# The combine of a routed feed-forward: gathers from slots against scattered rows and plain loads

### What does this kernel compute?

```python
def _L0_ffn_ref(hidden_states, gate_w, gate_b, w1, w3, w2):
    x = hidden_states.reshape(T, D)                      # T = 16 * 512, D = 128
    logits = x @ gate_w + gate_b
    probs = jax.nn.softmax(logits.astype(jnp.float32), axis=-1)
    top_w, top_idx = jax.lax.top_k(probs, TOP_K)         # TOP_K = 2
    top_w = top_w / jnp.sum(top_w, axis=-1, keepdims=True)
    combine = jnp.zeros((T, NUM_EXPERTS), jnp.float32)
    combine = combine.at[jnp.arange(T)[:, None], top_idx].set(top_w)
    h = jax.nn.silu(jnp.einsum('td,edf->tef', x, w1)) * jnp.einsum('td,edf->tef', x, w3)
    out_e = jnp.einsum('tef,efd->ted', h, w2)
    out = jnp.einsum('ted,te->td', out_e, combine)
    return out.reshape(B, S, D)

x = _layernorm(x + attention(x))                         # kept as x1
x = _layernorm(x + _L0_ffn_ref(x, gate_w, gate_b, w1, w3, w2))
```

### Which lines change?

Each row of x1, and so each slot of `x_slots`, is four columns wider: the token's row number (from 1; padding slots hold zero), its first expert, and its two weights. A block reads these beside its rows, and seven small operations of VectorE make of them, for each slot, a row of `y_rows` and a weight. ScalarE applies the weight as it copies the block's result out of PSUM. GpSimd scatters each block's result into `y_rows`, which holds a list in order of token for each token's first expert, another for its second, and spare rows for padding. The combine then loads both lists with plain DMAs, and VectorE adds them to x1 a whole group at a time. The scatters of the second chunk's x1 rows are issued one to a block step, among the scatters of results, instead of all ahead. `rest` becomes a part of `arena`, and further uses of x1, `weight` and `y_stored` are adapted to this.

```diff
@@ -57,7 +57,11 @@
 CG = 4
-ZERO_COLS = 8 * D
+ROW_COL, FIRST_COL, WEIGHT_COL = D, D + 1, D + 2
+XC = WEIGHT_COL + TOP_K
+ZERO_COLS = 8 * XC
 ROUTING_SLOTS = {0: (0,), 1: (1, 2), 2: (3, 4), 3: (5, 6), 4: (7, 8), 6: (10,), 8: (12,), 9: (13,), 10: (14,)}
@@ -148,13 +152,18 @@
-        self.x_slots, self.y_slots = (
-            [nc.dram_tensor(f"{name}{c}", [n * P, D], F32, kind="Internal").ap() for c, n in enumerate(self.blocks)]
-            for name in ("x_slots", "y_slots"))
+        self.x_slots = [nc.dram_tensor(f"x_slots{c}", [n * P, XC], F32, kind="Internal").ap() for c, n in enumerate(self.blocks)]
+        self.second = self.tiles * P + 1
+        self.y_rows = nc.dram_tensor("y_rows", [3 * self.second + 2 * P, D], F32, kind="Internal").ap()
+        self.row_i = sb("row_i", [P, self.tiles], I32)
+        self.spare_i = sb("spare_i", [P, 2], I32)
+        self.spare = sb("spare", [P, 2])
         self.iota_i = sb("iota_i", [P, E], I32)
         self.rank = sb("rank", [P, E])
-        self.block_i = sb("block_i", [1, wide_b], I32)
-        self.block_no = sb("block_no", [1, wide_b])
+        self.block_i = sb("block_i", [P, wide_b], I32)
+        self.block_no = sb("block_no", [P, wide_b])
         self.earlier = sb("earlier", [P, P], BF16)
@@ -163,11 +172,10 @@
-        self.weight = [sb(f"weight{k}", [P, self.tiles]) for k in range(TOP_K)]
...
-        self.block_e = sb("block_e", [1, wide_b])
+        self.block_e = sb("block_e", [P, self.n_blocks])
@@ -222,6 +230,8 @@
         pool.iota(self.block_i[:], [[1, max(self.blocks)]], base=0, channel_multiplier=0).then_inc(self.iota_made, 1)
+        pool.iota(self.row_i[:], [[P, self.tiles]], base=1, channel_multiplier=1).then_inc(self.iota_made, 1)
+        pool.iota(self.spare_i[:], [[P, 2]], base=2 * self.second, channel_multiplier=1).then_inc(self.iota_made, 1)
         pool.memset(self.earlier[:], 1.0).then_inc(self.made, 1)
@@ -285,7 +295,9 @@
             if c == 0:
-                dve.wait_ge(self.iota_made, 2)
+                dve.wait_ge(self.iota_made, 4)
+                link(v.tensor_copy(self.x1[:, :, ROW_COL], self.row_i[:]))
+                link(v.tensor_copy(self.spare[:], self.spare_i[:]))
                 link(v.tensor_copy(self.rank[:], self.iota_i[:]))
@@ -302,6 +314,7 @@
         elif stage == 4:
+            link(v.tensor_scalar(self.x1[:, t0:t0 + n, FIRST_COL], first_rank, -1.0, float(E), ALU.mult, ALU.add))
             link(v.tensor_tensor(one_hot1, ranks, per_tile(first_rank), ALU.is_equal))
@@ -316,8 +329,8 @@
             link(v.reciprocal(inverse, total))
-            link(v.tensor_tensor(self.weight[0][:, t0:t0 + n], prob1, inverse, ALU.mult))
-            link(v.tensor_tensor(self.weight[1][:, t0:t0 + n], prob2, inverse, ALU.mult))
+            link(v.tensor_tensor(self.x1[:, t0:t0 + n, WEIGHT_COL + 0], prob1, inverse, ALU.mult))
+            link(v.tensor_tensor(self.x1[:, t0:t0 + n, WEIGHT_COL + 1], prob2, inverse, ALU.mult))
         elif stage == 9:
@@ -345,11 +358,11 @@
-            e_of, by = self.block_e[:, 0:nb], self.block_no[:, 0:nb]
-            link(v.tensor_scalar(e_of, by, ends[0:1, 0:1], None, ALU.is_ge))
+            e_of, by = self.block_e[:, self.first_block[c]:self.first_block[c] + nb], self.block_no[:, 0:nb]
+            link(v.tensor_scalar(e_of, by, ends[:, 0:1], None, ALU.is_ge))
...
-                link(v.scalar_tensor_tensor(out=e_of, in0=by, scalar=ends[0:1, e:e + 1], in1=e_of, op0=ALU.is_ge, op1=ALU.add))
-            v.tensor_scalar(self.w_offset[:, self.first_block[c]:self.first_block[c] + nb], e_of, float(FF), None,
+                link(v.scalar_tensor_tensor(out=e_of, in0=by, scalar=ends[:, e:e + 1], in1=e_of, op0=ALU.is_ge, op1=ALU.add))
+            v.tensor_scalar(self.w_offset[:, self.first_block[c]:self.first_block[c] + nb], e_of[0:1, :], float(FF), None,
@@ -550,7 +563,7 @@
-                    sp.dma_start(x1[:, bass.ds(NT * t.batch(-2), NT), :], x1_now[:]).then_inc(x1_kept, 16)
+                    sp.dma_start(x1[:, bass.ds(NT * t.batch(-2), NT), 0:D], x1_now[:]).then_inc(x1_kept, 16)
@@ -1122,7 +1135,11 @@
-    x_in = [sb(f"x_in{p}", [P, D]) for p in range(2)]
+    x_in = [sb(f"x_in{p}", [P, XC]) for p in range(2)]
+    y_row = sb("y_row", [P, n_blocks], I32)
+    y_weight = sb("y_weight", [P, n_blocks])
+    second, spare_row, by_expert, first_weight, second_weight = (
+        sb(n, [P, 1]) for n in ("second", "spare_row", "by_expert", "first_weight", "second_weight"))
@@ -1130,7 +1147,7 @@
-    picks = [sb(f"picks{p}", [P, CG, TOP_K, D]) for p in range(2)]
+    picks = [sb(f"picks{p}", [P, TOP_K, CG, D]) for p in range(2)]
@@ -1200,10 +1221,28 @@
-            def store_beside(j, n):
-                if n in (1, PERIOD // 2 + 1) and not is_number(j, 0):
-                    store(j - 1, int(n > 1))
+            def pick(j, p):
+                g = j * 2 + p
+                if not is_number(j, 0):
+                    sp.wait_ge(summed, g - 1)
+                    sp.nop(nofuse=True)
+                for k in range(TOP_K):
+                    sp.dma_start(picks[p][:, k, :, :],
+                                 y_rows[bass.ds(g * CG * P + (1 + k * routing.second), CG * P), :].rearrange("(n p) d -> p n d", p=P),
+                                 ).then_inc(picked[p], 16)
+            def beside(j, n):
+                p, part = n // (PERIOD // 2), n % (PERIOD // 2)
+                if part == 0:
+                    if is_number(j, 0) and p == 0:
+                        y_all_scattered(sp, first_block[1])
+                    pick(j, p)
+                elif part == 1:
+                    if p == 1:
+                        store(j, 0)
+                    elif not is_number(j, 0):
+                        store(j - 1, 1)
@@ -1217,18 +1256,20 @@
                     sp.wait_ge(x_turned, t.block() + 1)
+                    sp.nop(nofuse=True)
+                    sp.wait_ge(meta_made, 2 * (t.block() + 1))
+                    sp.nop(nofuse=True)
                     load(t, 2)
-                if t.has(-3):
-                    sp.wait_ge(y_copied, t.block(-2))
-                    sp.dma_start(y_slots[t.chunk(-3)][t.rows(-3), :], y_out[t.parity(-3)][:]).then_inc(y_stored[t.parity(-3)], 16)
-            steps(sp, n_blocks, first_block[1], body, store_beside, beside_turns)
-            store(beside_turns - 1, 0)
-            with sp.Fori(beside_turns, n_groups // 2) as j:
-                store(j - 1, 1)
-                store(j, 0)
-            store(n_groups // 2 - 1, 1)
-            y_all_stored(sp, n_blocks)
+            steps(sp, n_blocks, first_block[1], body, beside, beside_turns)
+            store(beside_turns - 1, 1)
+            y_all_scattered(sp, n_blocks)
+            for g in tail[:2]:
+                pick(g // 2, g % 2)
+            for g in tail:
+                if g + 2 in tail:
+                    pick((g + 2) // 2, g % 2)
+                store(g // 2, g % 2)
             for p in range(2):
@@ -1239,8 +1280,6 @@
                                pattern=[[-1, P]], channel_multiplier=1).then_inc(made, 1)
-            routing.scatter(pool, 1)
             def scale(g):
@@ -1248,24 +1287,47 @@
-            for c, (t0, n_tiles) in enumerate(chunks):
-                y_all_stored(pool, first_block[c] + blocks[c])
-                for g in range(t0 // CG, (t0 + n_tiles) // CG):
-                    if g >= 2:
-                        pool.wait_ge(summed, CG * (g - 1))
-                    for n in range(CG):
-                        for k in range(TOP_K):
-                            pool.indirect_dma_start(
-                                out=picks[g % 2][:, n, k, :], out_offset=None, in_=y_slots[c],
-                                in_offset=bass.IndirectOffsetOnAxis(ap=slot[k][:, g * CG + n:g * CG + n + 1], axis=0),
-                            ).then_inc(gathered[g % 2], 16)
-                    if g >= 1:
-                        scale(g - 1)
-            scale(n_groups - 1)
+            def body(t):
+                if t.has(-3):
+                    pool.wait_ge(y_copied, t.block(-2))
+                    pool.indirect_dma_start(
+                        out=y_rows, out_offset=bass.IndirectOffsetOnAxis(ap=y_row[:, t.block(-3):t.block(-3) + 1], axis=0),
+                        in_=y_out[t.parity(-3)][:], in_offset=None).then_inc(y_scattered[t.parity(-3)], 16)
+            start = first_block[1] + 4
+            for c in range(-1, n_blocks + 3):
+                if c >= FIRST_STEPS and routing.sent[1] < TOP_K * chunks[1][1]:
+                    routing.scatter(pool, 1, 1)
+                body(Step(0, c, n_blocks, first_block[1]))
+                j, n = (c - start) // PERIOD, (c - start) % PERIOD
+                if 0 <= j < beside_turns and n % (PERIOD // 2) == 2:
+                    scale(j * 2 + n // (PERIOD // 2))
+            for g in tail:
+                scale(g)
...
             v = nc.vector
+            def of_slot(rows, at, block, p):
```

(105 more changed lines are left out.)

### Where does the old version spend its time?

One profiled execution on the slowest core, in us unless ns is written; L12 is line 12 of the kernel. 1 busy time (PEld: TensorE's weight loads), 2 busy tenths in 40 slices (PEclk: granted clock), 3 DMA queues, 4 the chain that ended last, 5 costly groups with the idle time before them and its releaser, 6 DMA issues. The chain is left out here.

```text
span 1251.9 us, 31963 instructions
## 1 busy us (share of the span) xinstructions
PE 1008.2 (81%) x10838; PEld 715.9 (57%) x10961; DVE 778.2 (62%) x1816; ACT 701.8 (56%) x1452; POOL 517.4 (41%) x532
## 2 busy tenths in 40 slices
PE   2888888888888888867788839999999997889700
PEld 0445555555554555534455528999999996778600
DVE  5677888878888888898765237333333335665334
ACT  1167777777777777745656525555555554445400
POOL 1133344443344443426888642720000017775075
PEclk9999999999999999988978559999999999999955
DMA  3822233223332223312315221321111113432122
GB/s 109 338 81 75 87 103 92 67 78 87 95 104 69 74 78 95 103 51 80 101 66 192 73 82 56 96 63 46 47 47 46 48 56 91 108 108 82 51 64 67
DMA packets 100281, 108.21 MB, mean 86 GB/s; under 512 B 16976, under 2 KB 79440, under 8 KB 100176
## 3 DMA queue, kind: packets, MB, share of 16 engines
q1 hardware_dynamic: 91024, 89.20, 23.7%
q0 software_dynamic: 8192, 16.79, 4.5%
q10 hardware_dynamic: 960, 0.79, 0.2%
HBM read 57.96 MB, written 43.78 MB: 81 GB/s over the span
## 5 line engine op out<-in xcount | busy, mean ns | idle before, releaser
L583 POOL TENSOR_SCALAR_AFFINE_SELECT probs<-probs 128x1024 f32<-128x1024 f32 x128 | 140.2, 1095 | 289.2 <-ACT probs L803 288.8
L803 ACT ACTIVATE probs<-t_bank 128x512 f32<-128x512 f32 x256 | 153.1, 598 | 178.3 <-PE t_bank L660 149.1
L1258 POOL DMA_INDIRECT picks<-y_slots,slot x128 | 123.6, 966 | 280.7 <-DMA y_slots<-y_out 204.6
L910 DVE TENSOR_REDUCE partial_max<-s_bank 128x4 f32<-128x512 f32 x256 | 176.0, 688 | 95.2 <-PE s_bank L666 93.1
L660 PE MATMUL t_bank<-arena 51*128 51x128 bf16 (+2 forms) x1792 | 215.9, 251 | 4.5 <-ACT probs L803 2.1
L722 PE MATMUL c_bank<-probs,v_aug 128*32 128x128 f32 (+2 forms) x3584 | 190.2, 339 | 0.0
L914 DVE TENSOR_REDUCE partial_max<-s_bank 128x4 f32<-128x512 f32 x256 | 174.0, 680 | 0.0
L1403 PEld LDWEIGHTS y_bank<-arena,h_t 128*128 128x128 f32 x1136 | 149.9, 193 | 18.5 <-issue 7.2
L1403 PE MATMUL y_bank<-arena,h_t 128*128 x1136 | 152.6, 278 | 2.9 <-ACT h_t L1358 1.5
L666 PE MATMUL s_bank<-arena 48*128 48x128 bf16 x1024 | 106.4, 227 | 59.2 <-DVE partial_max L910 40.1
L806 ACT ACTIVATE probs<-t_bank 128x512 f32<-128x512 f32 x256 | 152.7, 596 | 0.0
(11 more groups left out here) (156 smaller groups left out, 1707.5 us busy)
## 6 DMA issues: line engine op xcount, KB each, us to landing
parts<-part SPq DMA_DIRECT2D x96, 128.0 KB, 2.4
arena<-parts SPq DMA_DIRECT2D x128, 96.0 KB
x_in<-x_slots SPq DMA_DIRECT2D x142, 64.0 KB
y_slots<-y_out SPq DMA_DIRECT2D x142, 64.0 KB
arena<-parts SPq DMA_DIRECT2D x128, 64.0 KB
x_slots<-probs SPq DMA_DIRECT2D x16, 512.0 KB, 5.5
x_t<-in_x_t SPq DMA_DIRECT2D x16, 256.0 KB, 3.0
arena<-parts SPq DMA_DIRECT2D x128, 32.0 KB
```

Of the source, the lines that this page charges most:

```text
L583: pool.affine_select(out=blocks, in_=blocks, compare_op=ALU.is_ge, fill=0.0, base=0, pattern=[[0, PAIR * NT], [1, P]], channel_multiplier= ...
L803: act.activation(diagonal, t_bank[0][:], ACT.Exp, scale=SCALE).then_inc(t_taken[0], 1)
L910: nc.vector.tensor_reduce(partial_max[:, half, at, DIAG_CELL::CELLS], s_bank[0][:].rearrange("p (n c) -> p n c", n=NT), AX.X, ALU.max).the ...
```

### How long did it take before?

| | |
|---|---|
| time before, median of 3 | 1252.11 us (1246.85 to 1254.35) |
| the profiled execution's own time | 1253.66 us |
| its span | 1251.9 us |
| TensorE (PE) busy | 1008.2 us, 81% |
| VectorE (DVE) busy | 778.2 us, 62% |
| ScalarE (ACT) busy | 701.8 us, 56% |
| GpSimd (POOL) busy | 517.4 us, 41% |
| gathers `picks<-y_slots` | 128, 123.6 us busy, 966 ns each |

### What did the forecast say?

TensorE, and behind it GpSimd's gathers, were taken to bound the kernel until the last expert block, gathers to fill the tail after it; 1252 - 29 (tail) - 5 (idle beside blocks) + 1 (stores, slots) = 1219 us, range 1204 to 1238.

### Faster or slower?

Faster: a run takes 3.7% less time than it did.

The kernel after takes 1203.48 us (median of 4 runs, 1199.39 to 1206.71) against 1249.48 us for the kernel before on the same chip (1245.86 to 1254.35): ratio 0.9628, 95% interval 0.9579 to 0.9677. The forecast was 1219 us, range 1204 to 1238.

The account below looks back on a forecast made before the run.

Parts of the forecast that it names:

- Tail: After the last product: six groups without the roughly 40 gathers there, 41 us instead of 70, minus 29 us.
- Beside the blocks: Second chunk's blocks: 5 of TensorE's 14 us idle won; VectorE needs about 3.5 us a block beside a group.
- wider slots and finer stores: Wider slots and the finer stores of x1: a cost of plus 1 us.
- The other side: All 142 blocks: seven VectorE operations and late scatters delay each 0.3 us, 43 us, to 1262; slower by over 1% 0.05.

### Why the forecast held for the tail and failed beside the blocks

**The main cause.** GpSimd issued 128 gathers, one every 1.26 us, eight to a group of four tiles. Eight of them and the group's power (1.04 us, the operation that makes `rstd`) set the time of a group to 11.1 us, both beside the second chunk's blocks and after the last block. Beside the blocks VectorE waited for the gathers (21.8 us from 1050 to 1134 us), and TensorE waited for the next block's `x_in_t_lower`, which VectorE makes behind the sums. With each token's second gather left out and its first result read twice, the old kernel took 1204.23 us instead of 1253.38; with the new kernel's two wide sums in it, the weights left out and all gathers kept, it took 1255.06; with 128 gathers put back into the new kernel in place of its loads it took 1342.26 instead of 1203.48, of which 33.3 us are GpSimd's waits for `var_eps` ahead of ten groups' powers. The change moves the irregular step from 128 gathers in a rush to one scatter per block, which GpSimd issues while TensorE computes (27 in 80 us, 27.6 us busy), and leaves the combine with loads of 256 KB that land in 3.2 us.

That each indirect transfer costs GpSimd some 0.97 us for 128 rows is what the trace shows for gathers and scatters alike. The Trainium skill, "DMA: Bandwidth & Descriptors", section "SWDGE vs HWDGE vs iDMA", says that descriptors of DMAs issued from GpSimd are computed by software there, while those issued from SP are made by hardware. The trace agrees in the queue's occupation: two plain loads of 256 KB are issued by SP in about 1 us (1172.78, 1.03 us), what one gather of 64 KB takes on GpSimd.

**Tail: right.** The forecast was 41 us instead of 70, minus 29; the traces show 39.3 instead of 68.5, minus 29.2. Its parts were less exact, and their errors partly cancelled, which was luck: 6.8 us from the last copy to the first sum (forecast 8), 22.8 us from there to the last power (forecast 27 for six groups), and then 9.4 us to the end (forecast 6).

**Beside the blocks: the step that failed.** The prediction counted the seven small operations, by which VectorE makes a row and a weight for each slot, at up to 0.17 us each, 1.2 us a block, put VectorE's whole need beside a group at 3.5 us a block, near the 3.7 us in which a block passed in the kernel before, and so gave only 5 of 14 us of TensorE's idle time back. VectorE is in fact busy 2.7 us a block there (65.70 us for 24 blocks), a block passes in 3.0 us, and the last 70 blocks got shorter by 23.6 us. The term was mis-sized in two ways. First, a small operation's duration in the trace is not its price: they last 0.15 to 0.16 us each but start every 0.07 us where no wait stands between them. Seven took 0.67 us in all (from 1061.82 to 1062.49 in the kernel that does them twice), up to 0.83 us (1064.54 to 1065.37 in the kernel after). Without a group beside it VectorE is busy 58.30 of 100 us, 1.65 us a block, where the prediction had 2.2; that is most of what it had too much. The same kernel with all seven done twice paid 2.1 us a group, 0.7 us a block. By the summed durations it would have been 7 times 0.15, 1.1 us. The Trainium skill, "VectorE: DVE Perf Modes", section "Two Vector instructions with no wait between them", says that an instruction which is held starts only when every earlier one of VectorE has finished. The trace shows that these are not held: their starts lie 0.07 us apart under durations of 0.15. Second, the idle time was taken from a stretch of 84 us that holds 7.6 of the ten groups, and TensorE's work in it was partly done at a lower clock (0.96). Worked out by groups, the gain was to be read as ten times the old period less the new one: 11.1 less 8.9 us (the powers of the new kernel start 8.2 to 9.3 us apart, 79.85 us for nine), 2.2 us each, 22 in all. The old kernel with half of the gathers, in which neither GpSimd nor VectorE holds TensorE up, shows what was left to win: groups 8.3 to 8.7 us apart and 204.3 us for the last 70 blocks, against 208.3 after the change.

**The opening of the experts: a cost that the forecast did not have.** It put 1 us for wider slots and finer stores, and nothing for the seven operations there. The first 72 blocks take 208.2 us instead of 203.5. The two kernels without the columns' operations that were run besides (half of the gathers, wide sums) show 203.4 both, the one with gathers put back 209.2, and the one with the operations done twice 215.3. So what the change adds costs about 5 us there, and the operations done a second time cost 7 more. In the kernel after, 3.9 of the 4.7 us are lost by the start of the 17th block; in the steady blocks the operations cost nothing (100 of 100 us busy). VectorE also routes the second chunk in the opening, with 24.18 us busy from 742 to 770 us against 17.44 before, and the first product at the full granted clock comes some 10 us after the first transposition in the three kernels with the columns (741.9 to 752.0 us after) and some 5 us after it in the others (748.0 to 753.7 before). How the 5 us divide between the operations, the clock and the scatters of x1, which now go out one to a block, was not tried.

**Attention: not shown to be the change.** The experts start 6.1 us earlier in the profiled execution after. The kernel with gathers put back has the same attention and starts them at 749.4 us, later than the kernel before (748.0), and the one with doubled operations at 740.6. Each start is that of one profiled execution. What goes with it is the granted clock from 680 to 720 us, 0.76 after and 0.71 with doubled operations, but 0.57 before and 0.56 with the gathers put back. It would explain why the two spans differ by more than the medians: without it the stretches add up to minus 48 us, and the medians show minus 46. Why the clock fell at different times was not settled.

**The other side.** Seven operations and late scatters were to delay every block by 0.3 us. A steady block without a group takes 2.83 us, 2.82 before, so none was delayed to speak of. Beside the groups, where VectorE is fullest, three blocks take 8.9 us instead of the undisturbed 8.5, some 4 us in all, and the opening costs 4.7.

### What carries over to other kernels?

When an indirect transfer costs its issuing engine the same for 128 rows whichever way it goes, put it where each piece is ready early and one at a time, a scatter behind each block, and not where many are wanted at once, before a combine. Count a stage that follows a fixed-rate queue by periods (the old period less the new one, times the groups) rather than by another engine's idle time in a window. Price short operations by the distance of their starts, not by their durations, and look again at stretches in which their engine has other work. When a queue serves several streams in order, add to its own work what the next instruction in it waits for.

### What was not expected of the hardware?

The next indirect transfer starts some 1.26 us after the one before, and the queue is in order, so gathers and scatters in one queue hold up more than themselves. With the gathers put back beside the scatters, a group took 18.5 us where the queue's own work is 14.9 (eleven transfers and a power). The difference is GpSimd itself, which stood 3.4 us a group before the power until VectorE's `var_eps` came. From 1060 to 1210 us VectorE waited 67.6 us for gathers, ScalarE 61.2 us for scatters behind them (up to 8.2 us at a time), and TensorE 60.9 us for VectorE, at a granted clock of 0.78 on average. Which of VectorE's and ScalarE's waits would have held TensorE up alone was not tried. With the gathers halved in the old kernel instead, TensorE was busy without a gap at 1.00.
